# Selective scan on one core: a third of the eight products with C computed by GpSimd

## What was changed

The units whose product with C is made by POOL go from two (1 and 5) to three (1, 3 and 5). A third buffer of 4 KB per partition keeps the states of the third such unit. Unit 1 keeps its states in the first buffer, as it did; unit 3 takes the second and unit 5 the new one. DVE has five products a chunk in place of six, POOL three in place of two; the scans, the drives, the decays and PE's sums are the same in number and size.

```diff
-        ON_POOL = (1, 5)
+        ON_POOL = (1, 3, 5)
         NPW = len(ON_POOL)
         NDW = NU - NPW
         LAG = NB - 1
...
             m.wh = sb("weighed", [P, NB, SU, N])
-            m.kept = [m.cv[:], m.wdt[:].rearrange("p (j n) -> p j n", j=SU)]
+            m.kept2 = sb("kept", [P, SU, N])
+            m.kept = [m.cv[:], m.wdt[:].rearrange("p (j n) -> p j n", j=SU), m.kept2[:]]
```

## What the kernel has to compute

```python
dA  = jnp.exp(delta[..., None] * A)
dBu = delta[..., None] * Bm[:, :, None, :] * u[..., None]
def step(h, inp):
    dA_i, dBu_i, C_i = inp
    h = dA_i * h + dBu_i
    y = jnp.einsum('bdn,bn->bd', h, C_i)
    return (h, y)
...
return y + u * D
```

## The kernel as it stood

| what | value |
|---|---|
| time, median of 3 runs | 3023.85 us (3019.28 to 3027.33) |
| the profiled execution: its own time, its span | 3023.15 us, 3021.3 us |
| busy over the span: PE, DVE, ACT, POOL | 91%, 50%, 47%, 10% |
| the scan's eight chunks: from, to | about 2200 us, 2418 us |
| busy in 2200 to 2418: DVE, POOL, PE, ACT | 210.31, 181.04, 154.31, 85.24 us |

### Its profile

The page is one execution under the profiler, slowest core; times in us unless marked ns, Lnnn a source line. Parts: engine busy times, 40 slices in busy tenths (PEclk is TensorE's granted clock), DMA queues, the critical chain, the costliest instruction groups (busy, mean ns, idle before and its releaser), DMA issues.

```text
span 3021.3 us, 46275 instructions
## 1 busy us (share of the span) xinstructions
PE 2747.1 (91%) x18830; PEld 2066.5 (68%) x18830; DVE 1513.4 (50%) x2199; ACT 1409.3 (47%) x1949; POOL 313.6 (10%) x220
## 2 busy tenths in 40 slices
PE   7999999999997878999999999998977787699996
PEld 5787787787775565788788888875422233588885
DVE  4423423532535553352354245234689926488887
ACT  4545644644643231343354344333444325377774
POOL 1000000000000000000000000000088720200001
PEclk9999999999998989999999999999978899699998
DMA  4101101100002030310011011002000040499996
GB/s 148 44 2 45 45 1 44 45 23 23 15 1 106 1 114 25 119 45 12 34 45 34 12 45 45 1 15 76 15 28 0 0 162 3 182 354 358 353 360 208
DMA packets 72837, 240.67 MB, mean 80 GB/s; under 512 B 9624, under 2 KB 10264, under 8 KB 62528
## 3 DMA queue, kind: packets, MB, share of 16 engines
q1 hardware_dynamic: 71376, 233.78, 21.7%
q0 software_dynamic: 1280, 4.20, 0.4%
HBM read 225.83 MB, written 12.12 MB: 79 GB/s over the span
## 4 chain that ended last, share of the span: by engine, by line
PE 74%; DVE 12%; ACT 5%; issue 5%; DMA 2%; POOL 1%; DVEq 0%; SPq 0%; ACTq 0%; POOLq 0%
PE banks L496 19%; PE banks L484 15%; PE banks L2169 5%; PE banks L2193 5%; PE banks L504 5%; PE banks L539 5%; DVE banks L1688 3%; PE banks L864 2%; PE banks L554 2%; PE banks L1138 2%; DVE E_weighed L1697 1%; DVE A_ctx_lo L641 1%; PE banks L442 1%; PE banks L1181 1%; PE banks L1540 1%
## 5 line engine op out<-in xcount | busy, mean ns | idle before, releaser
L670 DVE TENSOR_REDUCE A_maxima<-A_probs 128x1 f32<-128x402 f32 (+1 forms) x192 | 128.5, 704 | 418.3 <-ACT A_probs L333 416.6
L668 DVE CUSTOM_DVE_ANT_0 D_probs<-banks,D_score_bias 128x402 f32<-128x402 f32 (+1 forms) x192 | 131.5, 713 | 384.3 <-PE banks L504 298.3
L2326 DVE TENSOR_TENSOR F_w_lo<-F_raw,F_w_hi 128x2048 fp32r<-128x2048 f32 x120 | 272.2, 2290 | 63.9 <-ACT F_w_hi L1989 62.1
L1989 ACT ACTIVATE F_w_hi<-F_raw 128x2048 fp32r<-128x2048 f32 x120 | 227.0, 1919 | 25.9 <-PE banks L2113 16.7
L1600 PE MATMUL banks<-E_weighed,ident 128*128 128x512 f32 x256 | 148.5, 735 | 64.4 <-POOL E_weighed L1450 51.3
L484 PE MATMUL banks<-A_ctx_hi,A_wk_hi 128*128 128x402 f32 x512 | 191.4, 374 | 1.2 <-DVE A_queriesT L700 1.2
L484 PE MATMUL banks<-D_ctx_hi,D_wk_hi 128*128 128x402 f32 x512 | 189.9, 371 | 0.0
L484 PE MATMUL banks<-A_ctx_hi,A_wk_lo 128*128 128x402 f32 x512 | 178.6, 349 | 0.0
L484 PE MATMUL banks<-A_ctx_lo,A_wk_hi 128*128 128x402 f32 x512 | 177.7, 347 | 0.0
L484 PE MATMUL banks<-D_ctx_hi,D_wk_lo 128*128 128x402 f32 x512 | 177.5, 347 | 0.0
L484 PE MATMUL banks<-D_ctx_lo,D_wk_hi 128*128 128x402 f32 x512 | 176.4, 345 | 0.0
(11 more groups left out here) (434 smaller groups left out, 6164.9 us busy)
## 6 DMA issues: line engine op xcount, KB each, us to landing
F_raw<-in_F_w_dram SPq DMA_DIRECT2D x120, 1024.0 KB, 6.0
A_ctx_raw<-in_ctx_dram SPq DMA_DIRECT2D x32, 804.0 KB, 4.3
D_ctx_raw<-in_ctx_dram SPq DMA_DIRECT2D x32, 804.0 KB, 4.4
C_w_raw<-in_C_w_qkv_dram SPq DMA_DIRECT2D x4, 1536.0 KB, 7.2
slot_rows_in<-F_tok SPq DMA_DIRECT2D x1, 3840.0 KB, 20.1
F_rows_in<-slot_rows_in SPq DMA_DIRECT2D x15, 256.0 KB, 5.3
slot_rows_out<-F_rows_out SPq DMA_DIRECT2D x14, 256.0 KB, 5.6
F_w_in<-in_F_w_in_dram SPq DMA_DIRECT2D x1, 3072.0 KB, 9.8
```

The costliest lines, as they stand in the source:

```text
L668: ins = dve.tensor_tensor_reduce(dst, src, side, 1.0, NEG, ALU.add, ALU.max, mx)
L670: ins = dve.tensor_reduce(mx, m.p[:, j, t0:t0 + n], AX.X, ALU.max)
L1989: act.activation(m.whi[j][:, n % 2, :], m.raw[j][:, n % 2, :], ACT.Copy).then_inc(s[f"w{j + 1}_hi"], 1)
L2326: dve.tensor_tensor(m.wlo[j][:, n % 2, :], m.raw[j][:, n % 2, :], m.whi[j][:, n % 2, :].bitcast(F32), ALU.subtract).then_inc(s[f"w{j + 1}_ ...
```

## Forecast, written ahead of the run

The prediction took DVE to bound the scan's chunks: 8 x 1.40 = 11.2 us saved, less about 1 us for the ends and two full engines, so 3023.85 - 10.2, about 3013.6 us, range 3007 to 3022.

## Timing with the edit

Run time stayed within half a per cent, down by 0.37%.

The kernel after takes 3010.77 us (median of 9 runs, 3008.60 to 3017.09) against 3023.18 us before in the same comparison: ratio 0.9963, 95% interval 0.9952 to 0.9973, or 12.4 us less. The profiled execution after took 3010.77 us, its span is 3009.0 us.

The account below looks back on a forecast made before the run.

Parts of the forecast that it names:

- DVE bounds the chunk, 52.97 us busy of 54.00 in two chunks: Steady chunks of the scan: DVE sets the pace, so work taken off it shortens the scan until another engine is full.
- A unit left to GpSimd costs DVE 2.20 us and not 3.60, so 1.40 us a chunk: DVE in the scan: moving unit 3's product cuts a chunk from about 27.0 to 25.6 us, 11.2 us over 8 chunks.
- GpSimd has room for an eleventh instruction: 25.5 us against DVE's 25.6: GpSimd (POOL) in each chunk: eleven instructions need about 25.5 us, just within DVE's 25.6, with no wait that must recur.
- The way to slower: GpSimd still waits 3.86 us a chunk, a chunk of 29.4 us: GpSimd's wait for a scan stays: chunk 2.4 us longer, kernel about 3043 us; slower by over 0.3% had chance 0.07.
- PE gets more gaps but keeps room: PE in each chunk: 34 or 35 instructions, 19 us busy, more gaps with granted clock already at 0.87, but room remains.
- About 1 us comes off for the ends and for two full engines: Scan: about 1 us lost to first and last chunk and to POOL and DVE both full, leaving 10.2 of 11.2 us.
- The sum of 3013.6 us: Whole kernel: forecast time, 3023.85 us before the change less 10.2 us.
- The likeliest case named, faster by over 0.3%: Whole kernel: chance 0.56 for faster by over 0.3%, against 0.37 for within 0.3% and 0.07 for slower by over 0.3%.

## Looking back

### Why the prediction was right, and which step missed

The main cause: DVE sets the pace of the scan, and the change takes one product of 1.2 us, with its hand-over to the next scan, from it in each of eight chunks. The scan went from 218.30 to 206.75 us, the kernel from 3023.18 to 3010.77. With a product put back on DVE as extra work in the form of its own products, and all else as after the change, the scan took 215.84 us and the kernel 3020.53: 9.09 of the 11.55 us came back. The rest is the 0.65 us at the end of the scan (below) and that a product repeated beside another costs DVE 1.15 us, less than the 1.33 to 1.51 a chunk that the change saved.

- *DVE bounds the chunk, 52.97 us busy of 54.00 in two chunks.* Held. With the third buffer added, and DVE's work as before, a chunk stayed at 26.95 us and the kernel took 3022.81 us.
- *A unit left to GpSimd costs DVE 2.20 us and not 3.60, so 1.40 us a chunk.* Held but for a little: 1.51 and 1.42 in the first two chunks, 1.33 in each of the six of the loop. In the loop unit 3's scan starts 1.35 us after unit 2's product, before it was 1.26. With unit 3's product made by nobody it was 1.26 us again.
- *GpSimd has room for an eleventh instruction: 25.5 us against DVE's 25.6.* Held, and as narrowly: GpSimd was busy 51.02 of 51.23 us in two chunks, and its waits for scans went from 29.9 us to 0.6. With its third product left out the scan was only 0.58 us shorter.
- *The way to slower: GpSimd still waits 3.86 us a chunk, a chunk of 29.4 us.* It did not come: GpSimd makes its third product, 2.35 us, ahead of that wait, and the scan it waits for comes 1.33 us earlier in each chunk, so 3.86 us shrank to about 0.2. With the third product left out 2.40 us of it remained. Its neighbour is real, though: with four products on GpSimd a chunk took 27.7 us, DVE waited 26.6 us for drives, and the kernel took 3029.01 us.
- *PE gets more gaps but keeps room.* The gaps were more in number and not in time: its sums waited 38 times for products in the scan and not 27, but PE stood idle ahead of them 64.3 us in all against 64.4, and it was busy 36.13 of 51.23 us in two chunks, the same 71% as before. The room held: DVE waited for PE only at the last gate. The granted clock was 0.90 in those two chunks against 0.87 before, and chunks with the third product left out took the same 25.5 us at 0.93 and at 0.80.
- *About 1 us comes off for the ends and for two full engines.* This step missed. The end of the scan gave 0.65 us instead of taking any: the last gate waited 2.08 us for PE in place of 2.72, with the clock granted at 1.00 in that stretch against 0.83. The same 0.65 us came with the third buffer added and no product moved, so it does not belong to the product; the traces put it beside PE's clock, one trace of each kernel. Two full engines cost at most the 0.58 us above, and the distance of 1.33 to 1.35 us that makes them up was there as well with GpSimd idle 1.3 us a chunk. Hence 11.55 us in the scan and not 10.2.

The rest of the 12.4 us, about 0.9, is no larger than what the unchanged layers vary by: the first scan started between 2191.9 and 2199.8 us in seven traces. The sum of 3013.6 us was 2.8 us above the measured median: about 1.3 us from the step that missed, these 0.9, and 0.7 because the median of the kernel before was 3023.85 us when the sum was made and 3023.18 in the comparison. The likeliest case named, faster by over 0.3%, is where the ratio of 0.9963 falls, but its interval reaches up to 0.9973, so that it is over 0.3% is not shown.

Where the remaining 0.1 us a chunk in front of unit 3's scan comes from stays open. It is not that GpSimd is full: with the extra product on DVE GpSimd stood idle 1.3 us a chunk, and the scan still started 1.33 us after unit 2's product. Nor is a wait for an earlier product of GpSimd enough, since unit 5's scan has one too and starts after 1.26 us.

### What to carry to other kernels

When two engines share a pipeline, add up each engine's instructions for one period by the distance of their starts, not by their busy time: 25.6 us for DVE against 25.5 for GpSimd said that one more product fits and a second one does not, and with four products on GpSimd the kernel took 3029.01 us. GpSimd's wait in the profile before is the room there is; use it up and stop. Look at the operands before counting on overlap: here GpSimd and a busy DVE ran side by side while each DVE instruction read one operand from PSUM, and a DVE product with both operands in SBUF took 2.21 us in place of 1.22.

### What the runs showed of the hardware

A DVE product with both sources in SBUF and GpSimd's instructions held one another up. Beside GpSimd it took 1.81 us in the first chunk, 7.16 us in the second and 2.21 us in the loop, while GpSimd's product beside it in the loop took 3.33 us in place of 2.35; with one source in PSUM an extra product took 1.22 us and GpSimd's stayed at 2.35. The Trainium skill, page "SBUF — State Buffer", section "Who interferes with whom", has the rule: a DVE instruction with two SBUF inputs contends with a GpSimd instruction that reads SBUF, and one with at most one such input, outside the modes that the page calls 2-port, does not. The traces agree, with the numbers above. The one of 7.16 us did not get in after the GpSimd instruction that it met but only after two more that followed without a gap.

This also bears on why the move works at all: DVE's scans and products each have one source in PSUM, and beside them GpSimd's pieces stayed at 2.35 us, as before the change, though DVE was busy 50.16 of 51.23 us.
